# Where the two halves of an attention output are added: ScalarE, VectorE and GpSimd share it differently

## What was changed

For six pairs (3, 4, 6, 7, 8, 9) of the program of layers 0 and 1, ScalarE copies only the remainder half of each head's output. A new function `head_sum` on VectorE adds it to the high half, which it reads from PSUM, one head at a time; it stands behind the first mask of a slot, or at the slot's start where the slot has no masks or has them late. TensorE's product of the next head then waits for that sum and not for the copies. Of the other pairs, pair 1 is now added on GpSimd, where it was on VectorE. In the last program the last head's high half isn't copied either, and the sum of its pair is made in parts. The counts of the semaphore `oT_summed` are now by head.

```diff
--- before.py
+++ after.py
@@ -342,6 +342,10 @@
 
         return h >= HEADS_ALL - 2
 
+    def in_place(h):
+
+        return h // 2 in ((3, 4, 6, 7, 8, 9) if later else ())
+
     def at_the_end(h):
 
         return out is not None and h == HEADS_ALL - 1
@@ -438,10 +442,31 @@
         if j > 0:
 
             engine.wait_ge(oT_lo, j)
+        if at_the_end(2 * j + 1):
+
+            engine.wait_ge(oT_copied, 2 * j + 1)
+            ops.tensor_tensor(oT_sum[0:HEAD], oT_parts[HI][0:HEAD], oT_parts[LO][0:HEAD], ALU.add)
+            for step, at in enumerate(tokens_of(j)):
+
+                engine.wait_ge(oT_copied, 2 * j + 2 + step)
+                ops.tensor_tensor(oT_sum[HEAD:P, at], oT_bank(2 * j + 1)[0:HEAD, at], oT_parts[LO][HEAD:P, at],
+                                  ALU.add).then_inc(oT_summed, 1 if step else 2)
+            return
         for step, at in enumerate(tokens_of(j)):
 
             engine.wait_ge(oT_copied, 2 * j + 2 + step)
-            ops.tensor_tensor(oT_sum[:, at], oT_parts[HI][:, at], oT_parts[LO][:, at], ALU.add).then_inc(oT_summed, 1)
+            ops.tensor_tensor(oT_sum[:, at], oT_parts[HI][:, at], oT_parts[LO][:, at], ALU.add).then_inc(oT_summed, 1 if step else 2)
+
+    def head_sum(dve, h):
+
+
+        if h % 2 == 0 and h > 0:
+
+            dve.wait_ge(oT_lo, h // 2)
+        own = slice(h % 2 * HEAD, (h % 2 + 1) * HEAD)
+
+        dve.wait_ge(oT_copied, h + 1)
+        nc.vector.tensor_tensor(oT_sum[own], oT_bank(h)[0:HEAD], oT_parts[h % 2][HEAD:P], ALU.add).then_inc(oT_summed, 1)
 
     def output_lo(engine, ops, j):
         place = j % OT_RING
@@ -461,6 +486,10 @@
             step = ops.tensor_scalar(normed_x[:, q], res[:, n % BATCHES, q], mean_var[0][:, q, 0:1], 0.0,
                                      ALU.subtract, ALU.max)
         step.then_inc(centred, 1)
+
+    def sum_on_pool(done):
+
+        return bool(later) and done + 1 in START[1:-1] and not in_place(2 * done)
 
     def pair_done(s, last):
 
@@ -585,8 +614,11 @@
             nc.gpsimd.tensor_tensor(lo, later_staged(n), exact(hi), ALU.subtract).then_inc(later_lo, 1)
 
         def slot(s, follow):
+            shared = pair_done(s, True)
+            if shared is not None and sum_on_pool(shared):
+                output_sum(pool, nc.gpsimd, shared)
             now, ahead, done = head_at(s), head_at(s + 2), pair_done(s, follow is not None and s == LAST - 1)
-            if done is not None:
+            if done is not None and not in_place(2 * done):
                 output_sum(pool, nc.gpsimd, done)
             if s in NORM_AT and own_norm(NORM_AT[s]):
                 centre(NORM_AT[s], pool, nc.gpsimd)
@@ -675,13 +707,20 @@
 
         def copy_output(h):
 
-            if h % 2 == 0 and h >= 2:
-
-                act.wait_ge(oT_summed, h // 2)
+            if in_place(h) and h >= 2 and (h % 2 or in_place(h - 2)):
+
+                act.wait_ge(oT_summed, h - 1)
+            elif h % 2 == 0 and h >= 2:
+
+                act.wait_ge(oT_summed, h)
             act.wait_ge(oT_done, h + 1)
             own = slice(h % 2 * HEAD, (h % 2 + 1) * HEAD)
+            if in_place(h):
+                nc.scalar.activation(oT_parts[h % 2][HEAD:P], oT_bank(h)[HEAD:P], ACT.Copy).then_inc(oT_copied, 1)
+                return
             for at in tokens_of(h // 2 if h % 2 else None):
-                nc.scalar.activation(oT_parts[HI][own, at], oT_bank(h)[0:HEAD, at], ACT.Copy)
+                if not at_the_end(h):
+                    nc.scalar.activation(oT_parts[HI][own, at], oT_bank(h)[0:HEAD, at], ACT.Copy)
                 nc.scalar.activation(oT_parts[LO][own, at], oT_bank(h)[HEAD:P, at], ACT.Copy).then_inc(oT_copied, 1)
 
         def output_hi(j):
@@ -690,7 +729,7 @@
                 act.wait_ge(front_done, through("y", BATCH_OF[j - OT_RING], 1))
             for step, at in enumerate(tokens_of(j)):
 
-                act.wait_ge(oT_summed, j + 1 + step)
+                act.wait_ge(oT_summed, 2 * j + 2 + step)
                 nc.scalar.activation(oT[HI][:, j % OT_RING, at], oT_sum[:, at], ACT.Copy).then_inc(oT_hi, 1)
 
         def exps(j, group, n):
@@ -914,12 +953,20 @@
             if follow is not None and s == LAST - 1:
                 follow.dve(dve, SUMMED)
                 done = None
-            if done is not None:
+            if done is not None and not sum_on_pool(done) and not in_place(2 * done):
                 output_sum(dve, nc.vector, done)
             late = s in LATE_SCORES
+            fresh = head_at(s - 2)
+            if fresh is not None and not in_place(fresh):
+                fresh = None
+            sum_first = fresh is not None and (ahead is None or late)
+            if sum_first:
+                head_sum(dve, fresh)
 
             def next_masks():
                 for n in range(4):
+                    if n == 1 and fresh is not None and not sum_first:
+                        head_sum(dve, fresh)
                     if n == 2 and s in H_AT and before:
                         norm_last(H_AT[s])
                     mask_scores(ahead // 2, ahead % 2, n)
@@ -1206,6 +1253,9 @@
                 if at_the_end(h):
 
                     pe.wait_ge(front_read, through("y", ALL_BATCHES - 2, 1))
+                elif h > 0 and in_place(h - 1):
+
+                    pe.wait_ge(oT_summed, h)
                 elif h > 0:
 
                     pe.wait_ge(oT_copied, h)
```

## The computation

```python
def attention(h, adj, Wq, Wk, Wv, Wo, bo):          # layer 0 and 3: 4 heads of 64; layer 1: 8 heads
    sim = einsum('bhid,bhjd->bhij', q, k) * 64 ** -0.5
    sim = where(adj, sim, -max)                      # layer 1: adj | eye
    out = einsum('bhij,bhjd->bhid', softmax(sim), v)
    return out.reshape(b, n, heads * 64) @ Wo + bo

h = maximum(layernorm(x), 0); x = x + attention_0(h)
h = maximum(layernorm(x), 0); x = x + attention_1(h)
h = maximum(layernorm(x), 0); x = x + gated_graph_layer(h)
h = maximum(layernorm(x), 0); x = x + attention_3(h)
```

## The kernel as it stood

| | before |
|---|---|
| time, median of 3 runs | 516.58 us |
| profiled execution, its own time | 516.45 us |
| its span | 514.7 us |
| PE busy | 477.1 us (93%) |
| DVE busy | 342.5 us (67%) |
| ACT busy | 340.6 us (66%) |
| POOL busy | 272.7 us (53%) |
| mask and row minimum, L892 DVE | 128 times, 685 ns |
| remainder of transposed probabilities, L908 DVE | 120 times, 684 ns |
| product with the values, L1219 PE | 248 records, 414 ns |

### Its profile

How to read it: one execution, slowest core, us unless ns; L and a number is a source line. 1 busy time by engine, 2 the same in 40 slices (tenths; PEclk the granted TensorE clock), 3 DMA queues, 4 the chain that set the end, 5 groups by cost and what they waited for, 6 DMA issues and landing times. The chain is left out here.

```text
span 514.7 us, 7883 instructions; the slowest of 8 cores (514.3 to 514.7 us)
## 1 busy us (share of the span) xinstructions
PE 477.1 (93%) x2808; PEld 387.5 (75%) x2808; DVE 342.5 (67%) x773; ACT 340.6 (66%) x710; POOL 272.7 (53%) x289
## 2 busy tenths in 40 slices
PE   7979889998889999989999999999999999889895
PEld 6657667877668778767988888888788877667684
DVE  4885698679988885875457455453354465988853
ACT  2797858696799985997364554544435445768972
POOL 2676497543965642567754534426344345556460
PEclk9999999999999999999999999999999999999999
DMA  7201101000000000070150000000000020000011
GB/s 201 46 21 43 41 22 22 0 2 1 1 1 0 2 1 0 2 204 2 41 144 0 1 0 2 0 1 0 1 1 1 0 83 1 9 2 2 3 41 42
DMA packets 12727, 12.70 MB, mean 25 GB/s; under 512 B 1680, under 2 KB 11024, under 8 KB 12688
## 3 DMA queue, kind: packets, MB, share of 16 engines
q1 hardware_dynamic: 12688, 12.20, 9.1%
HBM read 11.14 MB, written 1.05 MB: 24 GB/s over the span
## 5 line engine op out<-in xcount | busy, mean ns | idle before, releaser
L577 POOL TENSOR_SCALAR L_probs<-L_probs,L_row_recip 128x512 f32<-128x512 f32 x128 | 87.7, 700 | 92.0 <-DVE L_row_recip L901 91.5
L701 ACT ACTIVATE L_probs<-L_probs,L_row_shift 128x512 f32<-128x512 f32 x128 | 91.6, 717 | 39.4 <-DVE L_row_shift L892 39.4
L908 DVE TENSOR_TENSOR L_pT<-L_pT_ps,L_pT 128x512 fp32r<-128x512 f32 x120 | 79.2, 684 | 12.0 <-ACT L_pT L716 11.0
L1893 POOL TENSOR_TENSOR L_a<-L_a_full,L_a 128x512 fp32r<-128x512 f32 x32 | 41.6, 1302 | 85.5 <-ACT L_a_full L1928 85.5
L892 DVE CUSTOM_DVE_ANT_0 L_probs<-L_scores_ps,L_mask 128x512 f32<-128x512 f32 x128 | 80.8, 685 | 6.8 <-PE L_scores_ps L1163 6.8
L1195 PE MATMUL L_pT_ps<-ident,L_probs 128*128 128x128 f32 x480 | 68.2, 279 | 15.1 <-DVE L_pT L908 12.6
L1195 PEld LDWEIGHTS L_pT_ps<-ident,L_probs 128*128 128x128 f32 x480 | 52.2, 141 | 34.5 <-DVE L_pT L908 17.0
L1219 PE MATMUL L_oT_ps<-L_pT,L_v_sb 128*128 128x512 f32 x248 | 72.6, 414 | 2.5 <-ACT L_oT_part L685 2.5
L716 ACT ACTIVATE L_pT<-L_pT_ps 128x512 fp32r<-128x512 f32 x120 | 67.5, 596 | 2.3 <-PE L_pT_ps L1195 1.8
L1925 ACT ACTIVATE L_a<-L_a_full 128x512 fp32r<-128x512 f32 x32 | 20.2, 632 | 59.9 <-DVE L_a_full L2000 59.8
L1163 PE MATMUL L_scores_ps<-L_kT,L_qT 64*128 64x512 f32 x384 | 54.1, 410 | 4.3 <-DVE L_row_shift L892 1.4
(11 more groups left out here) (177 smaller groups left out, 861.0 us busy)
## 6 DMA issues: line engine op xcount, KB each, us to landing
L_first_stage<-L_qkv SPq DMA_DIRECT2D x6, 256.0 KB, 4.5
L_later_stage<-L_qkv SPq DMA_DIRECT2D x12, 128.0 KB, 3.2
L_w_stage<-L_W_cols SPq DMA_DIRECT2D x2, 512.0 KB, 7.5
L_attn_stage<-L_attn_t SPq DMA_DIRECT2D x4, 256.0 KB, 5.3
L_mix_stage<-L_A_w_t SPq DMA_DIRECT2D x4, 256.0 KB, 5.9
out<-res SPq DMA_DIRECT2D x4, 256.0 KB, 2.5
res<-x SPq DMA_DIRECT2D x4, 128.0 KB, 3.1
adj_sb<-adj SPq DMA_DIRECT2D x2, 256.0 KB, 7.2
```

The costliest lines, as they stand in the source:

```text
L577: nc.gpsimd.tensor_scalar(part, part, row_recip[:, h % 4, q:q + 1], 1.0, ALU.mult, ALU.mult,).then_inc(probs_ready, 1)
L701: nc.scalar.activation(part, part, ACT.Exp, bias=row_shift[:, h % 4, q:q + 1], scale=-1.0, accum_out=row_sum[:, h % 4, q:q + 1],).then_inc ...
L908: nc.vector.tensor_tensor(pT[LO][:, i % RING], pT_bank(h, t), exact(pT[HI][:, i % RING]), ALU.subtract).then_inc(pT_lo, 1)
L1893: nc.gpsimd.tensor_tensor(a_sb[LO][:, t], a_full[:, t], exact(a_sb[HI][:, t]), ALU.subtract).then_inc(tanh_lo, 1)
```

## A guess before measuring

The prediction took TensorE to bound the kernel where the change acts (busy 19.71 of 20 us from 160 to 180 us). It summed 516.6 + 3.5 - 1.6 = 518.5 us, with a range of 514.8 to 521.5 us.

## On the chip

About level: a run takes 0.24% more time than it did.

The change made the kernel a little slower: 517.67 us (median of 13 runs, 517.33 to 518.58) against 516.55 us, a ratio of 1.0024 with a 95% interval of 1.0016 to 1.0031, so 1.1 us. One of the 13 runs of the kernel before was a slow one (560.76 us), and the ratio leaves it out.

A forecast was written before the change was run, and what follows sets the result against it.

The forecast's parts named there:

- ScalarE's copy is off the path: Twelve heads: ScalarE's copies end before the slot's first exponential can start, so each removed copy (0.59 us) becomes idle time.
- The bank comes late, 0.30 to 0.47 us a slot, 3.5 us in all: Twelve heads: TensorE's next product waits until the sum has read the bank; 0.38 us each, 4.6 us, taken as 3.5.
- The masks and remainders shift too, so slack gives little back: VectorE behind the sum: following masks and remainders shift by 0.6 us as well, so later slack gives little back.
- sums that come one copy earlier: Ends of two batches: the sums come one copy earlier, part of the 1.6 us given back.
- GpSimd's sums vanish and ScalarE's 3.9 us of waits with them, 1.6 us given back in all: ScalarE's four waits for GpSimd's sums, 3.9 us, mostly vanish; with batch ends and kernel end, 1.6 us comes back.
- The sum: Whole kernel: 516.6 us plus 3.5 us lost, less 1.6 us given back, makes 518.5 us.
- The rival story: TensorE makes up the late product within each slot, only shorter batch ends remain: about 515.0 us; no separate chance given.

## Afterwards

### Why the prediction was right

The main cause of the 1.1 us: for twelve heads TensorE may write the output's bank only when VectorE's sum has read it, and that sum stands behind the slot's first mask. After the change TensorE waits six times for that sum, and the starts of its products with the values lose 3.6 us at the places that the bank holds. A kernel in which TensorE had such a wait alone (for the slot's second mask, with nothing more on VectorE) took 1.88 us more for the stretch of these heads than one without the six pairs; with the whole change the stretch grew by 2.15 us. Without the six pairs, but with the rest of the change, the kernel took 515.91 us against 516.58 us before, so all of the loss lies in them.

- **ScalarE's copy is off the path.** Right. ScalarE's busy time fell from 340.6 to 335.0 us, and the kernel became slower; in a slot at 162 us ScalarE waits 0.85 us for the first mask where it had waited 0.40 us.
- **The bank comes late, 0.30 to 0.47 us a slot, 3.5 us in all.** The mechanism was right, and so was the sum, by luck. The 0.30 us was read in a slot at 155 us that belongs to a pair which the change leaves alone; nothing moved there. The 0.47 us slot lost 0.62 us. In all, the first halves of the products lose 3.6 us on one core, three of them (0.89, 0.92 and 0.62 us) most of it, and half of the twelve under 0.1 us each. The slots differ by when the first mask starts. Where VectorE is still busy when the scores are ready, the mask and the sum behind it come late: the mask of the slot that loses 0.89 us starts 0.37 us after TensorE's transposes. Where VectorE waits for the scores, it starts 0.6 us ahead of them, and TensorE finds the sum done.
- **The masks and remainders shift too, so slack gives little back.** Half right. The shift costs 1.2 us at the second halves of the products, a term that the forecast did not add. One more pass of VectorE in the same twelve slots, with no wait for the bank, cost 1.13 us of the stretch. But the slack gave more than little: 2.6 us of the 4.8 us lost came back. Of this, 1.3 us is at the ends of two batches, where VectorE had added a whole pair ahead of the first mask and now does not. The forecast had booked something near this, sums that come one copy earlier there. TensorE's waits for VectorE's remainders fell from 5.4 us in ten to 3.6 us in six over the stretch on one core.
- **GpSimd's sums vanish and ScalarE's 3.9 us of waits with them, 1.6 us given back in all.** This is the step that failed in its reason. ScalarE's wait for the sums is 4.0 us after the change: only 0.79 us of the 3.9 us was for one of the six pairs, the rest was for pairs that GpSimd still adds, and pair 1, moved to GpSimd, brought a new wait of 0.82 us. Still that stretch became 0.25 us shorter; the likely reason, not tested, is that VectorE's next mask no longer stood behind its sum. The change at the last head of the kernel, alone, took 516.22 us against 516.58 us, 0.4 us. These two are the 0.7 us that was given back outside the twelve heads.
- **The sum.** Forecast were 3.5 - 1.6 = 1.9 us more; the time shows 1.1 us more. As measured, 4.8 us is lost and 2.6 us comes back in the twelve heads, which leaves 2.2 us, and 0.7 us comes back elsewhere; that gives 1.5 us, and the whole time is known to 0.4 us either way. So the loss was forecast 1.3 us too small and what is given back 1.7 us too small. That the two errors nearly cancel is luck.

The rival story, that TensorE would make up the late product within each slot, was right for about half of the loss: 2.6 of 4.8 us came back, but in a few places, slots later, rather than within each slot. The Trainium skill, Perfetto Trace Analysis, section Matmuls, advises that independent groups of matmuls should rotate through PSUM banks, so that one is evacuated during the next. The output of these heads has a single bank in this program, and the wait that the new reader made is there in the trace, 2.8 us in six waits; a kernel with a second bank for it wasn't tried.

Two things stay open. The first is how the 2.15 us divides between the bank and the pass. Neither kernel with one of them alone has the change's load on VectorE: both keep two whole sums of a pair that the change removes, and the one with the wait alone waits 2.1 us more than the change does, in three places, and gets it back in the halves behind them. A kernel that copied both halves, so that VectorE had its twelve passes and TensorE did not wait for them, grew by 1.52 us; an estimate that sets right its two slots in which the pass itself was slow leaves nothing of this (138.9 against 139.16 us), which speaks for the bank. The second is the whole time of the kernel with the pass alone, 518.30 us, 1.3 us over its kernel before. Its profiled execution, the quickest of its eleven (516.74 us), shows only 1.13 us over the kernel without the six pairs, which is itself 0.7 us faster than before. By the mean of the eight cores over all runs it is 0.8 us over its kernel before, and the kernel with the wait alone 1.05 us. What its slower executions add was not profiled, so by the whole times the pass and the wait are not told apart.

### What to carry to other kernels

When a buffer's last reader moves to another engine, compare the new reader's place in that engine's queue with the moment when the writer wants the buffer back: the pass itself took 0.68 us, but standing behind a mask it made TensorE's next product up to 0.9 us late. Work taken from an engine that waits at the next step anyway (ScalarE here, 0.40 us of idle before the mask) buys nothing. And where two new delays fall into the same slot, price them one at a time and together: a wait alone of 1.88 us and a pass alone of 1.13 us stood against 2.15 us for the whole change. Moving the sum ahead of the first mask took the wait away and made the kernel 4.6 us slower still. Before a wait is booked as given back, look for whose work it is: three of the four waits that were to vanish belonged to pairs that the change left alone.

### What the runs showed of the hardware

A VectorE addition of 64 x 512 float32 took 0.68 us with one operand in PSUM, in all twelve slots of the kernel after, on all eight cores, also in the three where a GpSimd instruction was running beside it. In a kernel that copied both halves and added them from SBUF it took 0.68 to 0.69 us in ten slots, and 1.56 and 1.20 us in two where GpSimd was running, the same two on all eight cores. In the second of these two it ended at 171.87 us, 0.54 us after GpSimd's second pass had ended (171.33 us), as if it had waited for GpSimd part of the time. The Trainium skill, SBUF — State Buffer, section "SBUF: two separate sides", has VectorE and GpSimd share a port pair as an exclusive lock, which a VectorE instruction with two SBUF inputs needs against a GpSimd instruction that reads SBUF. By that rule these two slots should be slow and the PSUM form should not, and the trace agrees (1.56 and 1.20 against 0.68 us). In one slot it doesn't, on any of the eight cores: at 126.45 us on core 4 the addition from SBUF took 0.68 us inside a GpSimd subtraction that reads SBUF (126.05 us, 1.15 us long).
